# Two cross-attention and feed-forward layers: half of the first normalisation, and constants and sums, moved from the prologue into the first loop units; the output bias as a row of a matmul

**Profile.** One profiled execution on the slowest core, in us unless ns is written; L12 is line 12 of the kernel. 1 busy time (PEld: TensorE's weight loads), 2 busy tenths in 40 slices (PEclk: granted clock), 3 DMA queues, 4 the chain that ended last, 5 costly groups with the idle time before them and its releaser, 6 DMA issues.

```text
span 1228.6 us, 16201 instructions
## 1 busy us (share of the span) xinstructions
PE 1139.6 (93%) x5354; PEld 852.6 (69%) x5354; DVE 884.9 (72%) x1540; ACT 680.1 (55%) x834; POOL 287.2 (23%) x191
## 2 busy tenths in 40 slices
PE   4899999999999999999999999999998699868867
PEld 3576777777777777777777777777676577645546
DVE  5677777766677777776666777777774678877878
ACT  3355555556655555555665555555555344455655
POOL 6322221322211111111122111111111200056531
PEclk9899999999999999999999999999999799978888
DMA  6000000000000000000000000000000000000001
GB/s 168 20 20 20 3 9 0 0 0 0 0 0 0 0 0 0 0 0 0 0 0 0 0 0 0 0 0 1 1 1 1 1 1 1 1 1 1 1 0 35
DMA packets 9109, 8.73 MB, mean 7 GB/s; under 512 B 3026, under 2 KB 7828, under 8 KB 8980
## 3 DMA queue, kind: packets, MB, share of 16 engines
q1 hardware_dynamic: 4756, 6.40, 1.7%
q10 hardware_dynamic: 4320, 1.90, 0.6%
HBM read 7.25 MB, written 1.05 MB: 7 GB/s over the span
## 4 chain that ended last, share of the span: by engine, by line
PE 80%; DVE 12%; issue 3%; ACT 2%; POOL 1%; DMA 1%; DVEq 0%; ACTq 0%
PE ps L1092 21%; PE ps L1094 21%; PE ps L1093 21%; PE ps L1125 9%; PE ps L1247 2%; DVE max_part L821 2%; DVE gmax L993 1%; DVE x_centred L779 1%; DVE gsum L1000 1%; DMA x_tok<-in_x_dram 1%; DVE p_lo L836 1%; PE ps L1099 1%; DVE tile_stats L760 1%; PE ps L1301 1%; PE ps L1131 1%
## 5 line engine op out<-in xcount | busy, mean ns | idle before, releaser
L549 ACT ACTIVATE p_hi<-ps 128x1024 fp32r<-128x1024 f32 x256 | 262.9, 1027 | 365.4 <-PE ps L1094 365.3
L821 DVE TENSOR_REDUCE max_part<-ps 128x1 f32<-128x512 f32 x512 | 336.6, 684 | 82.1 <-PE ps L1125 81.7
L438 POOL TENSOR_TENSOR p_lo<-p_full,p_hi 128x1024 fp32r<-128x1024 f32 x64 | 151.7, 2392 | 689.4 <-ACT p_full L555 689.4
L555 ACT ACTIVATE p_full<-ps 128x1024 f32<-128x1024 f32 x256 | 260.8, 1019 | 0.0
L836 DVE TENSOR_TENSOR p_lo<-p_full,p_hi 128x1024 fp32r<-128x1024 f32 x192 | 241.3, 1257 | 8.5 <-ACT p_full L555 7.5
L1125 PE MATMUL ps<-ctxT_hi,q_hi 96*128 96x512 f32 x512 | 204.7, 410 | 6.1 <-DVE max_part L821 5.1
L1092 PE MATMUL ps<-p_hi,ctx_hi 128*97 128x512 f32 x512 | 204.6, 400 | 2.5 <-DVE p_lo L836 1.3
L1092 PE MATMUL ps<-q_hi,ctxT_hi 100*128 100x512 f32 x512 | 205.9, 402 | 0.5 <-ACT p_full L555 0.5
L1094 PE MATMUL ps<-q_hi,ctxT_lo 100*128 100x512 f32 x512 | 202.9, 396 | 0.0
L1094 PE MATMUL ps<-p_hi,ctx_lo 128*97 128x512 f32 x512 | 202.3, 395 | 0.0
L1093 PE MATMUL ps<-q_lo,ctxT_hi 100*128 100x512 f32 x512 | 202.1, 395 | 0.0
(11 more groups left out here) (243 smaller groups left out, 1265.3 us busy)
## 6 DMA issues: line engine op xcount, KB each, us to landing
weight_stage<-in_w_dram SPq DMA_DIRECT2D x3, 576.0 KB, 3.6
x_tok<-in_x_dram ACTq DMA_DIRECT2D x4, 256.0 KB, 12.4
out_dram<-x_tok SPq DMA_DIRECT2D x4, 256.0 KB, 2.3
ctxT<-in_ctxT_dram SPq DMA_DIRECT2D x1, 768.0 KB, 8.6
ctx_k<-in_ctx_dram ACTq DMA_DIRECT2D x1, 768.0 KB, 10.9
wq0T<-in_wq_dram SPq DMA_DIRECT2D x1, 512.0 KB, 3.9
wo<-in_wo_dram SPq DMA_DIRECT2D x1, 512.0 KB, 10.3
wk0T<-in_wk_dram SPq DMA_DIRECT2D x1, 384.0 KB, 5.3
```

What stands on the lines that cost most here:

```text
L438: pool.tensor_tensor(p_lo[:, j % 4, :], p_f[:, j % 2, :], f32(p_hi[:, j % 4, :]), ALU.subtract).then_inc(pl_pool_done, 1)
L549: nc.scalar.activation(p_hi[:, j % 4, :], src, ACT.Exp, scale=SCORE0).then_inc(ph_done, 1)
L555: nc.scalar.activation(p_f[:, j % 2, :], src, ACT.Exp, scale=SCORE0).then_inc(pf_done, 1)
L821: nc.vector.reduce_max(mx_part[:, k // NC, k % NC:k % NC + 1], ps[:, max_bank(k, first), :], axis=AX).then_inc(mx_read, 1)
```

**Timings so far.**

| what | before |
|---|---|
| time, median of 3 (us) | 1229.21 |
| profiled execution: its own time (us) | 1230.38 |
| profiled execution: span (us) | 1228.6 |
| busy TensorE matmul (us, share) | 1139.6 (93%) |
| busy VectorE | 884.9 (72%) |
| busy ScalarE | 680.1 (55%) |
| busy GpSimd | 287.2 (23%) |
| DMA from 0 to 20 us: share of the engines, GB/s | 0.93, 258 |
| TensorE busy in 0 to 20, 20 to 46 us | 4.93, 20.04 |
| TensorE busy in 76 to 112, 112 to 148, 148 to 184 us (36 us each) | 34.81, 33.27, 36.00 |

**Task.**

```python
xn = (x - mean(x)) / sqrt(var(x) + 1e-5)            # per token
q, k, v = xn @ Wq, context @ Wk, context @ Wv        # 8 heads of 128
sim = (q @ k.T) * 128 ** -0.5                        # per head, 2048 x 2048
sim = (sim - mean(sim)) * 1.5 + mean(sim)            # the row mean drops out of the softmax
attn = softmax(sim)
x = x + (attn @ v) @ Wout + bout
```

**Patch.** Chunks 0 and 1 are still normalised and transposed in the prologue. The statistics of chunks 2 and 3 are taken by VectorE at step 0 of units 0 and 1, the power -1/2 by GpSimd, the scaling at step 2, the transposes at step 3 (into the bank of the projections), the copy of the high part by ScalarE at step 3, and the low part at step 4. The weight sums, thresholds and head masks go into units 2 and 3, the later constants on GpSimd into unit 0. Only head 0's A is made at once; the A of all heads is made between the first eight score blocks of unit 0 and the B between blocks 10 to 13. The context's transposed load is issued once chunk 0 of x has landed. The bias is loaded into row 96 of head 0's `Bh`, where the row of denominators multiplies it. Head 0's loop body is written out, and the hardware loop covers heads 1 to 6. In the last head, the second normalisation's statistics are taken at step 0 instead of 2 and the scaling at step 2 instead of 4. The diff is cut to its core:

```diff
             sp.dma_start(wk0[:], t["wk0"]).then_inc(ld_w0, 16)
-            sp.dma_start(ctxT[0:C, :], t["ctxT"]).then_inc(ld_ctx, 16)
+            sp.wait_ge(ld_x[0], 16)
+            sp.dma_start(ctxT[0:C, :], t["ctxT"]).then_inc(ld_ctxT, 16)
             sp.dma_start(wv0[:], t["wv0"]).then_inc(ld_b0, 16)
             sp.dma_start(wo0[:], t["wo0"]).then_inc(ld_b0, 16)
+            sp.wait_ge(B_zero, 1)
+            sp.dma_start(Bh[C:C + 1, 0, 0:D], t["bout"]).then_inc(ld_bout, 16)
...
-            pool.wait_ge(A_lo_done, 1)
-            current_head(0, None)
+            pool.wait_ge(ctxT_hi_done, NC)
+            pool.tensor_tensor(ctxT_lo[:], ctxT[:], f32(ctxT_hi[:]), ALU.subtract).then_inc(ctx_lo_done, 1)
+            pool.wait_ge(ln_hi, 2)
+            pool.tensor_tensor(chunk(xT_lo, 1), turned1, f32(chunk(xT_hi, 1)), ALU.subtract).then_inc(ln_lo, 1)
             pool.wait_ge(ctx_hi_done, 1)
-            pool.tensor_tensor(ctxT_lo[:], ctxT[:], f32(ctxT_hi[:]), ALU.subtract).then_inc(ctx_lo_done, 1)
-            pool.wait_ge(ctx_hi_done, 2)
             pool.tensor_tensor(ctx_lo[:], ctx_k[:], f32(ctx_hi[:]), ALU.subtract).then_inc(ctx_lo_done, 1)
-            pool.wait_ge(ln_n, NC)
...
-            def pool_body(h, weights=None, last=False):
+            def pool_body(h, weights=None, first=False, last=False):
                 for qb in range(NC):
                     for j in range(POOL_LOW):
                         p_low(h * NC + qb, j)
+                    if first and qb < 2:
+                        inverse_root(1, qb + 2)
                     if last and qb:
                         inverse_root(2, qb - 1)
...
+            def constants_and_first_weights():
+                later_constants()
+                split_weights(0)
+
+            pool_body(0, weights=[constants_and_first_weights, split_some((1,)), split_some((2,)), split_some((3,))], first=True)
...
-            act.dma_start(bout[:], t["bout"].broadcast_to([P, D])).then_inc(ld_bout, 16)
             act.dma_start(ctx_k[:, :, 0:C], t["ctx"].rearrange("(i p) c -> p i c", p=P)).then_inc(ld_ctx, 16)
-            act.wait_ge(c_ones, 3)
+            act.wait_ge(c_ones, 1)
             load_function(ACT.Sqrt)
             first_std(0)
-            act.wait_ge(A_done, 1)
-            copy(A_hi[:].rearrange("p (b h) c -> p b (h c)", b=2), ps[:, A_BANK:A_BANK + 2, 0:4 * C]).then_inc(A_hi_done, 1)
-            for n in range(1, NC):
-                first_std(n)
-            act.wait_ge(ld_ctx, LD_CTX)
-            copy(ctxT_hi[:], ctxT[:]).then_inc(ctx_hi_done, 1)
-            ln_high(1)
+            act.wait_ge(A0_done, 1)
+            copy(Acur[:, 0, :], ps[:, Q_BANK, 0:C]).then_inc(A0_hi_done, 1)
+            ln_high(1, 0)
+            first_std(1)
...
             q_high(0, 0)
+            act.wait_ge(ld_ctxT, 16)
+            act.wait_ge(c_ones, 2)
+            for n in range(NC):
+                copy(chunk(ctxT_hi, n), chunk(ctxT, n)).then_inc(ctxT_hi_done, 1)
+            act.wait_ge(ln_T, 2)
+            copy(chunk(xT_hi, 1), ps[:, ln_bank(1, 1), :])
+            copy(turned1, ps[:, ln_bank(1, 1), :]).then_inc(ln_hi, 1)
+            act.wait_ge(A_done, 1)
+            a_banks = ps[:, A_BANK:A_BANK + 2, 0:4 * C]
+            copy(A_full.rearrange("p (b h) c -> p b (h c)", b=2), a_banks)
+            copy(A_hi[:].rearrange("p (b h) c -> p b (h c)", b=2), a_banks).then_inc(A_hi_done, 1)
+            load_function(ACT.Exp)
+            act.wait_ge(ld_ctx, 16)
+            act.wait_ge(c_ones, 3)
             copy(ctx_hi[:], ctx_k[:]).then_inc(ctx_hi_done, 1)
-            load_function(ACT.Exp)
-            q_high(1, 1)
             act.wait_ge(B_done, 1)
             act.wait_ge(B_zero, 1)
             copy(Bh[0:C, :, 0:D], ps[0:C, 2:4, :].rearrange("p b (h d) -> p (b h) d", d=D)).then_inc(B_copied, 1)
             exps(0, 0, first=True)
+            q_high(1, 1)
             exps(0, 1, first=True)
 
-            def act_body(h, last):
+            def act_body(h, last=False, first=False):
...
+            def act_body(h, last=False, first=False):
                 for qb in range(NC):
...
+                        if first and qb < 2 and s == LN_TURN:
+                            ln_high(1, qb + 2)
...
-            for n in range(NC):
-                dve.wait_ge(ld_x[n], 16)
-                ln_stats(1, n)
-                if n:
-                    ln_scale(1, n - 1)
-            ln_scale(1, NC - 1)
-            dve.wait_ge(A_hi_done, 1)
-            nc.vector.tensor_tensor(A_lo[:].rearrange("p (b h) c -> p b (h c)", b=2), ps[:, A_BANK:A_BANK + 2, 0:4 * C],
-                                    f32(A_hi[:]).rearrange("p (b h) c -> p b (h c)", b=2),
-                                    ALU.subtract).then_inc(A_lo_done, 1)
-            ln_low(1)
+            def ln_low(k, n):
+                dve.wait_ge(ln_hi, NC * (k - 1) + n + 1)
+                nc.vector.tensor_tensor(chunk(xT_lo, n), ps[:, ln_bank(k, n), :], f32(chunk(xT_hi, n)),
+                                        ALU.subtract).then_inc(ln_lo, 1)
+
+
+            dve.wait_ge(ld_x[0], 16)
+            ln_stats(1, 0)
+            ln_scale(1, 0)
+            dve.wait_ge(A0_hi_done, 1)
+            nc.vector.tensor_tensor(Acur[:, 1, :], ps[:, Q_BANK, 0:C], f32(Acur[:, 0, :]), ALU.subtract).then_inc(acur_done, 1)
...
+            q_low(0, 0)
             for k in range(NMX):
                 max_block(0, k, first=True)
             max_join(NMX)
-            q_low(0, 0)
             dve.wait_ge(c_ident, 3)
             max_rows(0, 0)
...
-            dve.wait_ge(x_biased, 1)
-
...
+                        if first and s == 0:
+                            if qb < 2:
+                                dve.wait_ge(ld_x[qb + 2], 16)
+                                ln_stats(1, qb + 2)
+                            elif qb == 2:
+                                weight_sums()
                         if more:
                             if s == 2:
                                 q_low(qb + 1, i + 1)
+                                if first and qb < 2:
+                                    ln_scale(1, qb + 2)
+                                if first and qb == 3:
+                                    head_masks()
+                            if first and s == 4 and qb < 2:
+                                ln_low(1, qb + 2)
+                            if first and s == 4 and qb == 2:
+                                thresholds()
                             if s == len(MX_SLOTS) - 1:
                                 max_join(i * MXI + 2 * NMX)
                             if s == len(MX_SLOTS):
                                 max_rows(qb + 1, i + 1)
+                        if last and qb and s == 0:
+                            dve.wait_ge(mx_read, NMX + i * MXI + (MX_FROM[1] if more else 0))
+                            ln_stats(2, qb - 1)
                         if last and qb and s == 2:
-                            dve.wait_ge(mx_read, NMX + i * MXI + (MX_FROM[3] if more else 0))
-                            ln_stats(2, qb - 1)
-                        if last and qb and s == 4:
                             ln_scale(2, qb - 1)
...
             pe.wait_ge(ld_w0, LD_W0)
-            for h in range(H0):
-                last = mm(ps[:, A_BANK + h // 4, (h % 4) * C:(h % 4 + 1) * C], wq0[:, h, :], wk0[:, h, :], start=True, stop=True)
-                if h == 0:
-                    last.then_inc(p_free, CREDIT)
-            last.then_inc(A_done, 1)
+            mm(ps[:, Q_BANK, 0:C], wq0[:, 0, :], wk0[:, 0, :], start=True, stop=True).then_inc(A0_done, 1)
             pe.wait_ge(c_ident, 1)
-            ln_turn(1)
+            ln_turn(1, 0)
 
...
             project(0, 0)
+            ln_turn(1, 1)
             pe.wait_ge(qh_done, 1)
-            pe.wait_ge(ctx_hi_done, 1)
-            pe.wait_ge(ld_b0, LD_B0)
-            pe.wait_ge(ln_lo, NC)
             for k in range(NMX):
+                if k < NC:
+                    pe.wait_ge(ctxT_hi_done, k + 1)
                 if k >= 3:
                     pe.wait_ge(mx_read, k - 2)
                 max_scores(0, k, first=True)
-                if k % 2:
-                    h = k // 2
-                    last = mm(ps[0:C, 2 + h // 4, (h % 4) * D:(h % 4 + 1) * D], wv0[:, h, :], wo0[:, h, :], start=True, stop=True)
-            last.then_inc(B_done, 1)
+                if k < H0:
+                    last = mm(ps[:, A_BANK + k // 4, (k % 4) * C:(k % 4 + 1) * C], wq0[:, k, :], wk0[:, k, :],
+                              start=True, stop=True)
+                    if k == 0:
+                        last.then_inc(p_free, CREDIT)
+                    if k == H0 - 1:
+                        last.then_inc(A_done, 1)
+                if 10 <= k < 10 + H0 // 2:
+                    if k == 10:
+                        pe.wait_ge(A_hi_done, 1)
+                        pe.wait_ge(ld_b0, LD_B0)
+                    for h in (2 * (k - 10), 2 * (k - 10) + 1):
```

(171 more changed lines are left out.)

53 lines of the change are left out of this document (29 added, 24 removed).

**After the run.** The kernel now needs 0.5% less time.

The changed kernel takes 1223.49 us, the median of six runs (1221.81 to 1225.32); the kernel before, beside it, 1229.82. The ratio is 0.995, with a 95% interval of 0.9937 to 0.9963: 6.3 us faster. The profiled execution spans 1221.0 us, the one before 1228.6.

The account below looks back on a forecast made before the run. It took a serial chain through x's landing, VectorE and GpSimd to bound the kernel until 49 us, then a full TensorE. Terms -12.5 + 1 + 1.2 + 4.5 = -5.8 gave 1223 us, range 1217 to 1228.

Parts of the forecast that it names:

- a start of the head loop 11.5 us sooner: Prologue: with work removed or moved later, the head loop could start 12.5 us sooner, less about 1 given back.
- crowding: Prologue: A and B products between the score blocks on a cold TensorE give back about 1 us.
- 5.7 us given back in the loop: Head loop: deferred work costs 1.2 us of transposes plus 4.5 us of stalls, weight sums and masks.
- What holds the maxima: Prologue: chunk 1's scaling ends at 17.18, q_lo takes 0.60, maxima start at about 17.8 instead of 28.4, 10.6 us sooner.
- 1.9 us were to fall away: Before the head loop: the later q_lo falls away (0.6 us), the second projection moves behind the first scores (1.3).
- transposes and stalls: Units 0 and 1: four transposes twice, about 1.2 us of TensorE in all, and 2 us of stall in each unit.
- slack of little over 1 us in five steps: Head loop: VectorE has 3.3 us of work per step against 3.5 of matmuls; q_lo takes part of the slack.
- the stall: Units 0 and 1: VectorE's added statistics (1.4 us), scaling (1.1) and xT_lo (0.6) stall each unit by 2 us.
- Sums and masks: After units 0 and 1: the weight sums and masks cost 0.5 us.
- The strongest way to the other side: Units 0 and 1: the engine chain misses its step, TensorE waits 5 us more, ending about 1233; slower had chance 0.07.

**Why the prediction was right in its sum and wrong in two of its terms.**

The forecast was 1223 us, the measured time 1223.5. It was a sum of a start of the head loop 11.5 us sooner (12.5 less 1 for crowding) and 5.7 us given back in the loop. Measured were 14.0 and 7.7. Both terms were too small, by 2.5 and 2.0 us, and the errors cancelled: that the sum came within 0.5 us of the measured difference (5.8 forecast, 6.3 measured) is luck.

The main cause of the measured gain is the prologue: the sixteen maxima that stand before the head loop start at 16.28 us instead of 28.36, and the loop starts at 35.2 instead of 49.2. What the loop gives back is a little over half of that.

**What holds the maxima.** The prediction kept chunk 1 of x ahead of the maxima, with its landing left at 13.04 us and its scaling ending at 17.18, and so had them start at 17.8. This step failed twice. First, the row was misread: these lines of the kernel before, from the timelines of VectorE and GpSimd, show that 17.18 is the end of chunk 0's scaling, which stands behind chunk 1's statistics; chunk 1's own ends at 19.81.

```profile
14.38 1.57 DVE L765 TENSOR_SCALAR row_var<-mean_var 128x4 f32<-128x4 f32 x1
16.07 1.11 DVE L779 TENSOR_SCALAR x_centred<-x_tok,mean_var,row_scale 128x128 f32<-128x128 f32 x4
18.69 1.12 DVE L779 TENSOR_SCALAR x_centred<-x_tok,mean_var,row_scale 128x128 f32<-128x128 f32 x4
13.58 2.34 POOL L390 TENSOR_TENSOR sel<-sel_hi_rows,sel_lo_rows 128x1024 fp32r<-128x1024 f32 x1
```

The first of them is also stretched, 1.57 us under GpSimd's sum against 0.17 in the changed kernel, whose constants come later: moving them took about 1.4 us off this chain, a gain that the prediction put at nothing. In the changed kernel chunk 1 takes 3.1 us from the start of its statistics to the end of its scaling, so a landing at 13.04 would have let the maxima start near 16.8 (an estimate: 13.04, 3.1 and 0.7 for `q_lo`), already below 17.8. Second, chunk 1 is not what holds them. In the changed kernel chunk 1 is scaled from 12.95 to 14.06, `q_lo` is ready, and VectorE stands 1.62 us for the first score block, which waits for the context (landed at 14.68). The order of the loads sets this point. With the context's transposed load issued at once instead of behind chunk 0 of x, ScalarE's queue was held 5.95 us by issuing the context's other load, the maxima started at 19.4, and the kernel took 1225.3 us. With the bias broadcast put back beside the other loads, the context landed at 17.6, the maxima started at 19.2, and it took 1227.1. The prediction named the broadcast only as something that holds ScalarE's queue.

**The parts need each other.** In the kernel before, leaving out the two chunks alone moved the maxima by 2.0 us (ratio 0.9982), holding the context's load alone by 1.4 (0.9988), both together by 1.7 (0.9995, not told apart from no change), and both with a semaphore of its own for the transposed context by 3.0 (0.9975). Of the 9.1 us that are then missing to the changed kernel, 4.4 are the later landing, of which the broadcast accounts for 2.9 by the run with it put back. The other 4.8 lie after the landing, 6.4 against 1.6 us to the first maximum: before, ScalarE rounds the whole context and only then chunk 0 of x, so `xT_lo`, the projection and `q_hi` follow the landing; in the changed kernel they are done by then. That order is read from the traces; no run changed it alone, and none moved GpSimd's constants alone. Nor was the rest of the landing, 1.5 us, settled.

**Crowding and the stretch up to the first p_lo.** A and B products among the score blocks were put at 1 us; the maxima take 11.2 us instead of 9.8, so 1.4. Behind the maxima, 1.9 us were to fall away (`q_lo` and the second projection); it was 3.3, from 11.0 to 7.7. Part of the rest is the clock, which the sum left out. In the kernel before, the first scores start 0.43 us apart, the level of 1.2 GHz, after a TensorE that mostly waited. In the changed one the six ahead of the first exp start 0.23 us apart, after a denser stretch of maxima, about 1.2 us less; those from 30.9 to 34.2 us are 0.43 apart there too.

**What the loop gives back.** The prediction gave units 0 and 1 2.6 us each, transposes and stalls. Unit 1 took 2.2, which fits, with 3.1 us of VectorE's work and 0.6 of transposes in it. Its slack of little over 1 us in five steps is, by its own rows, 0.9 (five times 3.48 less 3.31). Unit 0 took 6.2, and here the mis-sized term is the stall: it counted only VectorE's own added work and left out that GpSimd's constants had moved into the same unit. GpSimd's select and sum of 128x1024 block a `p_lo` (2.09 instead of 1.22 us) and the scaling (2.83 instead of 1.11). VectorE's queue then runs late, TensorE stands 2.4 us and goes on at half clock. With the selectors built after the last head, unit 0 took 28.9 us instead of 33.2 and the kernel 1220.3. With the deferred normalising left out, unit 0 took 27.6 us and the kernel 1217.2. With both of these, unit 0 took 27.1 us and the kernel 1217.3. So the deferred work alone costs 1.8, the collision alone 0.5, and the two together 6.1, in part because the collision then also blocks the scaling: 2.6 us of VectorE instead of 0.9.

**Sums and masks.** They were put at 0.5 us in units 2 and 3. Unit 2 came out 1.3 us shorter than before, and unit 3 is 0.1 longer. By the trace that is the clock, which the sum left out. In the kernel before, TensorE stands 1.58 us in unit 2, and soon after, from 116.6 us, eight matmuls start about 0.43 us apart instead of 0.23, 1.5 us in all; the granted clock from 112 to 148 us is 0.95:

```profile
112.00:148.00 36.00, 33.27 (x139) 24.45 (x138) 26.81 (x35) 18.03 (x20) 9.80 (x5) 0.95 0.06 19
```

In the changed kernel TensorE stands 1.16 us there and keeps its 0.23. The work moved into the unit is not needed for that: the kernel before, with chunks 2 and 3 left out, the context's load held and a semaphore of its own for it, has the sums where they were, stands 1.63 us and keeps 0.23 as well, and its unit 2 takes 30.0 us. Why the clock fell in one and not in the other is open.

**The earlier statistics in the last head** were left out of the sum. The lead goes from 6.5 to 6.3 us over that head's last three units, so nothing is gained by its end, and no run changed this part alone.

**The strongest way to the other side** was a missed step in the chain between the engines that costs 5 us more in each of units 0 and 1. It did not come: unit 0 took 3.6 us more than forecast, from another cause, and unit 1 0.4 less.

**What to carry to other kernels.**

Before work is deferred from a prologue into a full loop, put the timelines of VectorE and GpSimd side by side in the slot it goes to: here the same GpSimd operations cost a unit 0.5 us where little of VectorE's work met them and 4.3 us where the deferred work did. In a prologue with several waits close behind each other, taking one out may bring little, here 1.4 and 2.0 us of the 12.1; find the whole set, the semaphores that two loads share and the order of an engine's work behind a landing included. Look at small loads too: with one of 64 KB that makes 128 copies of a row added, a large one landed 2.9 us later. And check which chunk a row belongs to before a sum rests on its end.

**What the runs showed of the hardware that was not expected.**

- Issuing a load can hold the issuing engine: 5.95 us for one load on ScalarE's queue where the transposed context was already queued, 1.38 where it was held back.
- With a broadcast of one row to 128 partitions added (issued at 3.12 us, landed at 9.5), the transposed context landed at 17.6 us instead of 14.7. From 12 to 16 us the DMA engines were 0.98 busy and moved 222 GB/s, against 1.01 and 301 without it. What links the two is open.
- A stand of TensorE of about 1.6 us in unit 2 was followed by eight matmuls 0.43 us apart in the kernel before (stand 1.58 us, unit 31.5), while in one of its variants they stayed 0.23 apart (stand 1.63 us, unit 30.0).
- What follows the close of the last unit took 279.3 us in the profiled execution before and 278.0 after, at a granted clock of 0.87 and 0.90. Over the profiled executions of all eleven kernels it lies between 278.0 and 281.0 us, so a difference of single spans holds up to 3 us of that, and the close of the last unit (6.3 us sooner) is the better measure of this change.
